# Second expert layer: all sixteen shared tiles ahead of the routed ones, none behind them

**Trace summary.** One profiled execution on the slowest core, in us unless ns is written; L12 is line 12 of the kernel. 1 busy time (PEld: TensorE's weight loads), 2 busy tenths in 40 slices (PEclk: granted clock), 3 DMA queues, 4 the chain that ended last, 5 costly groups with the idle time before them and its releaser, 6 DMA issues.

```text
span 827.3 us, 17047 instructions
## 1 busy us (share of the span) xinstructions
PE 661.9 (80%) x5854; PEld 488.2 (59%) x5854; DVE 562.5 (68%) x1222; ACT 441.5 (53%) x605; POOL 444.2 (54%) x548
## 2 busy tenths in 40 slices
PE   1977989887769999995889999877663079999990
PEld 0434545444658999995335555545563069999990
DVE  4778778775765666667468888878654046666667
ACT  1445677665455777774332222434562047777784
POOL 4951457865761666663324444544777706666630
PEclk9999999999798999999789999988997579999996
DMA  6910000000312333325100000000113122333247
GB/s 194 304 19 0 1 13 23 27 29 20 91 59 59 91 93 90 93 67 150 48 3 24 0 1 1 1 0 14 34 52 103 51 58 79 92 89 92 79 122 212
DMA packets 69216, 53.33 MB, mean 64 GB/s; under 512 B 8656, under 2 KB 62672, under 8 KB 68880
## 3 DMA queue, kind: packets, MB, share of 16 engines
q1 hardware_dynamic: 54064, 29.95, 14.2%
q0 software_dynamic: 9088, 18.70, 6.7%
q10 hardware_dynamic: 5984, 3.61, 1.5%
HBM read 29.47 MB, written 24.87 MB: 66 GB/s over the span
## 4 chain that ended last, share of the span: by engine, by line
PE 56%; DVE 16%; POOL 13%; issue 6%; ACT 5%; DMA 3%; SPq 0%; POOLq 0%; DVEq 0%; ACTq 0%
PE psum L1944 15%; PE psum L1926 13%; POOL xg L185 10%; PE psum L735 6%; PE psum L1127 4%; PE psum L719 4%; PE psum L1118 3%; PE psum L1909 2%; PE psum L1930 2%; DVE X L108 2%; PE psum L1169 2%; DVE win_mix L1045 1%; DMA xg<-xs,slots 1%; ACT win_xn L926 1%; DVE amax_net L1336 1%
## 5 line engine op out<-in xcount | busy, mean ns | idle before, releaser
L1744 POOL DMA_INDIRECT yt<-ffn_ys,ffn_xg x156 | 149.8, 960 | 117.7 <-DVE ffn_ys L1870 93.9
L1752 ACT ACTIVATE psum<-psum,scal 128x1024 f32<-128x1024 f32 x110 | 119.6, 1088 | 134.3 <-PE psum L1930 75.8
L1944 PE MATMUL psum<-W,ffn_hh 128*128 (+1 forms) x1760 | 168.0, 221 | 1.9 <-DVE ffn_hl L1856 1.9
L1944 PE MATMUL psum<-W,ffn_hl 128*128 (+1 forms) x880 | 160.1, 221 | 0.0
L1856 DVE SCALAR_TENSOR_TENSOR ffn_hl<-psum,scal,ffn_hh 128x1024 f16<-128x1024 f32 x110 | 141.1, 1283 | 27.2 <-ACT ffn_hh L1758 20.9
L185 POOL DMA_INDIRECT xg<-xs,slots x128 | 129.1, 1009 | 49.7 <-issue 32.1
L1944 PEld LDWEIGHTS psum<-W,ffn_hh 128*128 128x128 f16 x1760 | 145.9, 99 | 7.9 <-DVE ffn_hl L1856 2.3
L1758 ACT ACTIVATE ffn_hh<-psum,scal 128x1024 f16<-128x1024 f32 x110 | 122.6, 1114 | 3.5
L1926 PE MATMUL psum<-ffn_xT,W 128*128 128x256 f16 x936 | 115.2, 273 | 0.1
L1926 PEld LDWEIGHTS psum<-ffn_xT,W 128*128 x936 | 85.9, 98 | 11.6 <-issue 0.9
L1944 PEld LDWEIGHTS psum<-W,ffn_hl 128*128 128x128 f16 x880 | 86.9, 99 | 0.0
(11 more groups left out here) (214 smaller groups left out, 1111.9 us busy)
## 6 DMA issues: line engine op xcount, KB each, us to landing
ffn_xg<-xg SPq DMA_DIRECT2D x78, 129.0 KB
rows<-yt SPq DMA_DIRECT2D x32, 256.0 KB, 4.6
staged_w<-in_exp_w SPq DMA_DIRECT2D x16, 256.0 KB, 5.3
yt<-ffn_ys,ffn_xg POOLq DMA_INDIRECT x156
xg<-filler SPq DMA_DIRECT2D x16, 129.0 KB, 2.8
X<-in_x SPq DMA_DIRECT2D x8, 256.0 KB, 4.7
xg<-xs,slots POOLq DMA_INDIRECT x128, 2.3
out<-X ACTq DMA_DIRECT2D x8, 256.0 KB, 4.3
```

The source lines that it names most:

```text
L1744: pool.indirect_dma_start(out=yt_d, out_offset=bass.IndirectOffsetOnAxis(ap=xg[:, k % LOADS, t, 2 * D:].bitcast(u32), axis=0), in_=ys[:, k ...
L1752: act.activation(psH[i % 2][:], psH[i % 2][:], ACT.Silu, scale=scal[:, 3:4]).then_inc(silued, 1)
L1944: last = pe.matmul(psY[i % 2][:, t * D:(t + 1) * D], h[:, i % RING, rows], w, start=(c == 0 and k == 0), stop=(c == FC - 1 and k == 2))
```

**Old kernel.**

| what | value |
|---|---|
| time, median of 3 runs | 827.52 us (826.47 to 830.87) |
| the profiled execution's own time | 829.04 us |
| its span | 827.3 us |
| mean granted TensorE clock | 0.921 |
| PE busy | 661.9 us, 80% of the span |
| DVE busy | 562.5 us, 68% |
| ACT busy | 441.5 us, 53% |
| POOL busy | 444.2 us, 54% |

**Reference program.**

```python
base = silu(x @ base_w1) @ base_w2              # every token: the shared tiles
probs = softmax(x @ router_w)
top_w, top_i = top_k(probs, 2)
top_w = top_w / sum(top_w)
combine = zeros((T, 8)).at[arange(T)[:, None], top_i].set(top_w)
h_mid = silu(einsum('th,ehf->etf', x, exp_w1))  # only the chosen pairs are computed: the routed tiles
e_out = einsum('etf,efh->eth', h_mid, exp_w2)
out = base + einsum('eth,te->th', e_out, combine)
```

**Modification.** In the second expert layer the number of shared tiles ahead of the routed ones goes from 10 to `BASE_TILES`, which is 16. No shared tile stands behind the routed tiles there. The first expert layer keeps 12 ahead and 4 behind. All functions of `experts` take their order from `front`.

```diff
 Stage = namedtuple("Stage", "sync gpsimd scalar vector tensor done")
-FRONT = (12, 10)
+FRONT = (12, BASE_TILES)
```

**Outcome.** Change in run time: -0.67%.

The changed kernel takes 824.34 us (median of 13 runs, 815.86 to 825.03) against 828.5 us of the kernel before in as many runs. The ratio is 0.9933, with a 95% interval of 0.9911 to 0.9956: 5.5 us faster (3.6 to 7.4). The two medians lie 4.2 us apart and the two means 5.7 us, as three of the changed kernel's runs took only 816 to 818 us and one of the others 822 us. The profiled execution's span is 821.0 us, 6.3 us less than before. Not all of that is owed to the change, as will be seen.

The account below looks back on a forecast made before the run. TensorE was taken as bound by GpSimd's scatters and the first routed tile's load, then its own matmuls, until the DMA-bound result stage; 1.7 + 3.6 - 0.5, about 5 us off 827.5, gave 822.3 us, range 819.5 to 825.5.

Parts of the forecast that it names:

- TensorE's 14 us: Second expert layer: with six shared tiles moved ahead, TensorE ends about 14 us earlier, little of it reaching the kernel's end.
- its first term, 1.7 us: End of the routed tiles: the last one is mapped at about 790.8 us instead of 792.6 us, gaining 1.5 to 1.8 us.
- its second, 3.1 us net: Result stage: VectorE combines as rows land, closing a DMA gap of about 3.6 us, less about 0.5 us for contention.
- The six tiles fit into TensorE's wait: Before the routed tiles: six shared tiles, 15.9 us together, fit TensorE's 34.5 us idle time; routed tiles start unchanged.
- Most of the 16 us don't reach the end: Behind the routed tiles: the six shared tiles' 15.9 us partly covered storing, reading back and landing of the last routed rows.
- The last routed tile, no longer between shared tiles, brings 1.5 to 1.8 us: End of the routed tiles: without first maps of shared tiles around it, it waits only for its 3.57 us drain.
- Closing the idle DMA time brings 3.6 us, less 0.5 us for contention: Result stage: the DMA engines' idle time from 807.6 to about 811.2 us closes; contending loads and stores cost half a microsecond.
- The strongest way to the other side: First loads land as late, contending with stores; the gap only moves, scatters slip 1 us or two: 828.5 us. No separate chance.

**Why the prediction was right in the sum and wrong in two of its terms.**

The forecast was 822.3 us, 5 us faster, with most of TensorE's 14 us lost at the end. The measured median is 824.34 us, and the gain 5.5 us (ratio 0.9933, interval 0.9911 to 0.9956). The main cause is that nothing stands between VectorE and the routed rows any more. In the kernel before, VectorE was busy with the six shared tiles until 808.8 us, 10.5 us after the first rows were asked for; after the change it combines as they land, 4.1 us after. The result stage shrank from 28.95 us to 24.98 us. With the six tiles left out and ten ahead the kernel was 5.1 us faster; with sixteen ahead and six computed once more behind the routed ones it was 0.6 us faster (-1.3 to 2.4 us). So the gain goes with what stands behind the routed tiles, not with what stands ahead. That the sum fits so well is partly luck: its first term, 1.7 us, brought 0.2 us, and its second, 3.1 us net, brought 4.0 us in the profiled pair and 4.9 us on average of more profiles, so the two errors nearly cancel.

- **The six tiles fit into TensorE's wait.** Right. The wait fell from 34.5 us to 18.3 us, that is by six times 2.7 us, and GpSimd's scatters, which set when the routed tiles may start, kept their pace: from the first to the last it is 100.8 to 101.1 us in all eight profiles. The first routed transposes came at 666.35 us after and 667.11 us before, 5.3 and 5.5 us behind the start of the last scatter.
- **Most of the 16 us don't reach the end.** Right, and shown: taking the six tiles out of the kernel gave no more than moving them. Counted from the end of the last routed first map, TensorE was done 15.7 us sooner (5.5 us instead of 21.2 us). The rows of routed results have to be stored, landed and read back whatever TensorE does.
- **The last routed tile, no longer between shared tiles, brings 1.5 to 1.8 us.** Wrong. From the end of the last routed first map to VectorE's last copy it is 5.56 us after and 6.78 us before, so 1.2 us were there. But to the last store it is 8.57 us and 8.75 us: 0.2 us. The prediction followed TensorE and forgot the engine that stores: GpSimd needs 1.26 us a store and was still storing the two tiles ahead. With the last tile but one not stored, the last store came 0.5 us sooner, and VectorE's copy released the pair of stores that it belongs to. This term failed.
- **Closing the idle DMA time brings 3.6 us, less 0.5 us for contention.** The mechanism was half right and the term too small. The stage from the first load's issue to the end shrank by 4.0 us in the profiled pair. It took 24.05 us with the six tiles left out, 24.7 us with only two of them behind and 23.8 us with one routed tile not stored, against 29.5 us with six repeated behind. On average that is 24.4 us against 29.2 us, 4.9 us less. The idle DMA time by itself is not the loss. With seven slots instead of four for the loaded rows in the kernel before, the DMA engines did not fall idle, and yet the stage fell only to 27.56 us, since VectorE still started late and then ran without a wait for rows, 1.774 us a chunk. So the idle time cost 1.4 us, and the rest came from VectorE's late start: before, VectorE set the end, and afterwards the loads do. The half microsecond for contention is not measured by itself. The loads did take longer from issue to landing, at the median 5.2 to 5.3 us in these four profiles with at most two tiles behind and 4.8 and 5.0 us in the two with six (the last load 6.62 us instead of 6.04 us in the pair); that the stores are the reason is likely and not shown.
- **What bounds the end now.** With 1.05 MB in four loads less to read, and as much to compute, the stage took 21.98 us instead of 23.8 to 24.98 us, and VectorE ran without a wait for rows from the second chunk on. So the loads are the limit, with VectorE close behind. Once the loads are under way, the DMA slices of the changed kernel lie between 276 and 346 GB/s. The Trainium skill, "DMA: Bandwidth & Descriptors", section "Bandwidth", puts the limit for transfers between HBM and SBUF at about 358 GB/s a core when both cores of a pair stream. The highest slice here, 346 GB/s, is just below that, but this kernel runs on one core, and no run shows what holds its transfers at this rate.
- **The strongest way to the other side.** The prediction feared that the first loads would land as late as before, so that the idle DMA time only moves, and that the fuller front would delay the scatters. Half of the first came true: counted from the end of the last routed first map, the last store, which the first load waits for, started only 0.2 us sooner. But the stage behind it still shrank, as VectorE was free. The scatters were not delayed (100.8 to 101.1 us, as above).
- **Not in the forecast.** The profiled pair differs by 1.3 us more, in TensorE's clock. Behind the wait the engine starts at 1.2 GHz (granted clock 0.50 from 664 to 668 us in both), and the second map of the first shared tile took 1.34 us after and 2.56 us before. With sixteen ahead this map was fast in two of four profiles, with ten or fourteen ahead in none of four. The Trainium skill, "TensorE: Matmul & The Clock Gate", section "Part 1: The HAM clock gate", says that the point at which the clock rises differs from run to run, since its monitor runs freely. The two outcomes with one and the same front agree with that, though they lie further apart than the half microsecond either way that the section names: counted from the first transposes, the rise came about 3 us apart in the pair (granted clock 1.00 from 670 to 672 us after the change, 0.50 in the same stretch before). Whether the shorter wait makes the fast outcome likelier stays open. It is at most a small part of the gain: with sixteen ahead and six repeated behind the kernel was 0.6 us faster (-1.3 to 2.4 us).

Moving four tiles (fourteen ahead, two behind) gave all of the gain, 6.7 us (4.0 to 9.5): once VectorE is free before the first rows land, moving more brought nothing that shows.

**What to carry to other kernels.**

Work that is moved into an idle stretch is worth what its old place was covering less of: look for what else was in flight there. Here the first two tiles behind the routed ones hid under stores and reads, with 3.68 us of VectorE's wait to spare, and the last ones delayed VectorE. Before counting a drain that gets shorter, follow it to its last engine, and see whether that engine has a queue of its own.

**What the runs showed of the hardware that was not expected.**

- GpSimd starts an indirect store 0.28 us behind VectorE's copy when it has waited 0.85 us, and started one 0.77 us behind it after a wait of 2.34 us. The longer one was seen once; the cause is open.
- Behind a wait of 18 to 35 us TensorE ran 4.4 us or 5.7 us from the first transposes to the next ones, in the same instructions, as the clock rose one map earlier or later.
